# Top-p attention loop: the orders of three engines, and a split at column 1664

## What was changed

CE goes from 2400 to 1664, so ScalarE's passes have N - CE = 1663 columns in place of 927. VectorE signals the first guess of the next pair ahead of the two masked products, and the slope (now with a reciprocal on VectorE instead of a second power on GpSimd) lies between them. The second tile's row maximum and the moments of the next pair stand ahead of and behind the sort. On ScalarE the estimate of a pair comes ahead of the results of the pair before, and the two `result` evictions come behind the next logits. On TensorE the next logits lie between the transposes and the products of the pair before, and both adjacency products stand at the end of the round, on either side of the flag.

```diff
-    CE = 2400
+    CE = 1664
...
             def body(p, b):
                 for q in range(2):
                     if not is_first(p):
-                        products(p - 1, 1 - b, q)
+                        transposes(p - 1, 1 - b, q)
                     if not is_last(p):
                         logits(p + 1, q)
-                    mixed(p, q)
+                    if not is_first(p):
+                        products(p - 1, q)
+                mixed(p, 0)
                 pe.wait_ge(s_y, 2 * p + 1)
                 pe.wait_ge(s_open, p + 2)
...
                 op.then_inc(s_flag, 1)
+                mixed(p, 1)
...
             def body(p, b):
+                estimate(p, b, 0)
                 for q in range(2):
                     if not is_first(p):
                         results(p - 1, 1 - b, q)
-                    if q == 0:
-                        estimate(p, b, 0)
-                    if not is_first(p):
-                        result(p - 1, 1 - b, q)
+                        if q == 0:
+                            mixed(p - 1)
                     if not is_last(p):
                         logits(p + 1, 1 - b, q)
                     elif q == 0 and EVALS > 1:
                         estimate(p, b, 1)
+                    if not is_first(p) and q == 0:
+                        result(p - 1, 1 - b, 0)
                 if not is_last(p):
                     exponentials(p + 1, 1 - b)
-                mixed(p)
+                if not is_first(p):
+                    result(p - 1, 1 - b, 1)
...
-                signal(g, g.tensor_tensor(sg[:], s2[:], root[:], ALU.pow), s_sg, 2 * p + 1)
-                signal(g, g.tensor_tensor(rsg[:], s2[:], mroot[:], ALU.pow), s_sg, 2 * p + 2)
+                signal(g, g.tensor_tensor(sg[:], s2[:], root[:], ALU.pow), s_sg, p + 1)
...
             def first_guess(p, b):
-                v.wait_ge(s_sg, 2 * p + 2)
+                v.wait_ge(s_sg, p + 2)
                 own(v.scalar_tensor_tensor(far[:], sg[:], -1.28 * math.sqrt(2), far[:], ALU.mult, ALU.add))
                 signal(v, v.tensor_scalar(t[:, 0, :], far[:], -10.2, -0.01, ALU.max, ALU.min), s_t, (EVALS + 1) * p + 1)
-                v.wait_ge(s_sg, 2 * p + 3)
+
+            def slope(p, b):
+                own(v.reciprocal(rsg[:], sg[:]))
                 own(v.scalar_tensor_tensor(inv[:, b, :], rsg[:], 0.1755 / math.sqrt(2), S[:, b, :], ALU.mult, ALU.mult))
                 own(v.reciprocal(inv[:, b, :], inv[:, b, :]))
...
             def threshold(p, b):
                 v.wait_ge(s_flag, p + 1)
+                if not is_last(p):
+                    maximum(p + 1, 1 - b, 1)
                 settle(own, 2, both(b), lambda op: signal(v, op, s_open, p + 1))
                 if not is_last(p):
-                    maximum(p + 1, 1 - b, 1)
+                    moments(p + 1, 1 - b)
                 v.wait_ge(s_flag, p + 2)
...
                 threshold(p, b)
+                if not is_last(p):
+                    first_guess(p + 1, 1 - b)
                 masked(p, b, 0)
                 if not is_last(p):
-                    moments(p + 1, 1 - b)
+                    slope(p + 1, 1 - b)
                 masked(p, b, 1)
-                if not is_last(p):
-                    first_guess(p + 1, 1 - b)
```

More of the change, by code:

```diff
@@ L1356, in top_p_attention @@
         bend = st.sb("bend", [P, 2])
-        e, root, mroot = (st.sb(w, [P, 2]) for w in ("e", "root", "mroot"))
+        e, root = st.sb("e", [P, 2]), st.sb("root", [P, 2])
         below, above, thr, open_, hit, low, edge = (
@@ L1418, in logits, with transposes @@
                     pe.matmul(lg[:, c % 3, :CW], QT[:, (2 * p + q) * P:(2 * p + q + 1) * P], KT[:, j * CW:(j + 1) * CW], start=True, stop=True).then_inc(s_lg, 1)
-            def products(p, b, q):
+            def transposes(p, b, q):
                 u = 2 * p + q
@@ L1428, in products @@
                     op.then_inc(s_tr, 1)
+            def products(p, q):
+                u = 2 * p + q
                 pe.wait_ge(s_y, u + 1)
@@ L1452, in _ @@
             for q in range(2):
-                products(Q - 1, (Q - 1) % 2, q)
+                transposes(Q - 1, (Q - 1) % 2, q)
+                products(Q - 1, q)
         @st.block.scalar
@@ L1532, in _ @@
                 result(Q - 1, (Q - 1) % 2, q)
+            mixed(Q - 1)
             a.wait_ge(s_mix, Q)
@@ L1540, in _ @@
             own(g.memset(root[:], 0.5))
-            own(g.memset(mroot[:], -0.5))
             def spread_of(p):
                 g.wait_ge(s_s2, p + 2)
-                signal(g, g.tensor_tensor(sg[:], s2[:], root[:], ALU.pow), s_sg, 2 * p + 1)
-                signal(g, g.tensor_tensor(rsg[:], s2[:], mroot[:], ALU.pow), s_sg, 2 * p + 2)
+                signal(g, g.tensor_tensor(sg[:], s2[:], root[:], ALU.pow), s_sg, p + 1)
             def body(p, b):
@@ L1809, in _ @@
             first_guess(0, 0)
+            slope(0, 0)
             over_pairs(body)
```

## The computation

```python
def _top_p_attention(X, W1, W2, W3):
    q = X @ W1.T @ W2.T
    k = X @ W3.T
    probs = softmax(q @ k.T, axis=-1)
    idx = argsort(-probs, axis=-1)
    sp = take_along_axis(probs, idx, axis=-1)
    cs = cumsum(sp, axis=-1)
    keep_sorted = cs - sp < 0.9
    mask = zeros(probs.shape, bool).at[rows, idx].set(keep_sorted)
    A = probs * mask
    return A / maximum(A.sum(-1, keepdims=True), 1e-12)

for n in range(2):
    A = _top_p_attention(Xa, W1, W2, W3)
    Xf = R @ Xf
    Xa = A @ Xa
    Z = Z + Xf @ U1[n].T + Xa @ U2[n].T
```

## Where the time went without the edit

| what | value |
|---|---|
| time, median of 3 runs (lowest to highest) | 4197.45 us (4194.86 to 4202.59) |
| profiled execution: its own time / its span | 4194.63 us / 4192.9 us |
| busy over the span: PE, DVE, ACT, POOL | 3161.5, 3097.9, 2100.9, 441.2 us |
| 2500 to 2700 us (topp0): DVE, ACT, PE busy of 200 us | 180.83, 118.14, 169.59 us |
| 3500 to 3700 us (topp1): DVE, ACT, PE busy of 200 us | 180.91, 115.36, 144.11 us |
| masked product on DVE, L1772, one of 52 | 3684 ns |

### Profiler output for the unedited kernel

How to read it: one execution, slowest core, us unless ns; L and a number is a source line. 1 busy time by engine, 2 the same in 40 slices (tenths; PEclk the granted TensorE clock), 3 DMA queues, 4 the chain that set the end, 5 groups by cost and what they waited for, 6 DMA issues and landing times. The chain is left out here.

```text
span 4192.9 us, 53989 instructions
## 1 busy us (share of the span) xinstructions
PE 3161.5 (75%) x18163; PEld 2528.1 (60%) x18163; DVE 3097.9 (74%) x5415; ACT 2100.9 (50%) x3636; POOL 441.2 (11%) x283
## 2 busy tenths in 40 slices
PE   5996566667979858889999768877677477777575
PEld 4982222226867638889999446666565366556464
DVE  4765888882134459978888579988884899999894
ACT  3556555542010036668788455555453455655452
POOL 2000355550000000000000001110110010110010
PEclk7997898898989979999999989999899689889798
DMA  4970000004534336678888011111110011111111
GB/s 162 411 311 0 0 0 0 0 0 185 238 130 163 131 130 229 241 268 286 297 299 275 17 49 66 66 66 66 50 66 33 33 66 50 50 66 50 49 50 33
DMA packets 54060, 490.78 MB, mean 117 GB/s; under 512 B 9736, under 2 KB 16654, under 8 KB 27566
## 3 DMA queue, kind: packets, MB, share of 16 engines
q1 hardware_dynamic: 47008, 442.71, 28.7%
q10 hardware_dynamic: 6800, 45.04, 2.7%
HBM read 416.08 MB, written 71.64 MB: 116 GB/s over the span
## 5 line engine op out<-in xcount | busy, mean ns | idle before, releaser
L1427 PE MATMUL topp_ps<-ident,topp_E 128*128 128x128 f32 x1352 | 230.1, 333 | 295.5 <-DVE topp_rm L1775 293.1
L1427 PEld LDWEIGHTS topp_ps<-ident,topp_E 128*128 128x128 f32 x1352 | 199.7, 175 | 321.7 <-DVE topp_rm L1775 295.8
L1303 ACT ACTIVATE heads_PT<-heads_ps 128x512 f32<-128x512 f32 (+1 forms) x546 | 309.7, 567 | 119.3 <-PE heads_ps L1317 105.0
L1503 ACT ACTIVATE topp_PT<-topp_ps 128x512 f32<-128x512 f32 (+1 forms) x364 | 206.4, 567 | 322.4 <-PE topp_ps L1427 315.1
L832 PE MATMUL scan_y<-HT,ident 128*128 128x416 f32 x512 | 226.5, 567 | 133.0 <-POOL HT L848 127.7
L848 POOL TENSOR_TENSOR HT<-scan_H,scan_cs 128x832 f32<-128x832 f32 x128 | 254.3, 1986 | 612.1 <-DVE scan_H L894 612.1
L1407 PE MATMUL topp_mix<-topp_AT,SWl 128*128 128x256 f32 x1352 | 316.0, 393 | 1.4 <-DMA topp_AT<-adjT 1.4
L1317 PE MATMUL heads_ps<-ident,heads_L 128*128 128x128 f32 x2028 | 249.8, 283 | 82.5 <-DVE heads_L L1265 81.5
L1326 PE MATMUL heads_acc<-SW,heads_PT 128*128 128x128 f32 x2704 | 310.5, 275 | 0.0
L1326 PEld LDWEIGHTS heads_acc<-SW,heads_PT 128*128 128x128 f32 x2704 | 306.2, 192 | 0.0
L1239 DVE CUSTOM_DVE_ANT_0 heads_L<-heads_M,EP 128x3328 f32<-128x3328 bf16 x78 | 282.7, 3625 | 30.5 <-DMA heads_M<-masks 17.3
(11 more groups left out here) (391 smaller groups left out, 6482.5 us busy)
## 6 DMA issues: line engine op xcount, KB each, us to landing
topp_AT<-adjT SPq DMA_DIRECT2D x52, 1664.0 KB, 6.5
heads_row<-in_adj SPq DMA_DIRECT2D x27, 1663.5 KB, 8.1
adjT<-gcn_AT ACTq DMA_DIRECT2D x13, 3328.0 KB, 16.4
gcn_AT<-adjT SPq DMA_DIRECT2D x13, 3328.0 KB, 10.5
gat_AT<-adjT SPq DMA_DIRECT2D x13, 3328.0 KB, 10.5
heads_M<-masks SPq DMA_DIRECT2D x52, 832.0 KB, 6.4
gcn_row<-in_adj SPq DMA_DIRECT2D x25, 1663.5 KB, 13.6
XT<-in_adj SPq DMA_DIRECT2D x24, 1663.5 KB, 7.9
```

What stands on the lines that cost most here:

```text
L1303: signal(a, a.activation(PT[:, 4 * g:4 * g + n, :], ps[:, g, 0:n * P].rearrange("p (t w) -> p t w", w=P), ACT.Copy), s_ev, 7 * w + g + 1)
L1427: op = pe.transpose(ps[:, g % 3, r * P:(r + 1) * P], E[:, b, q, j * P:(j + 1) * P], k.ident[:])
```

## On the chip

About level: a run takes 0.2% more time than it did.

| what | before | after |
|---|---|---|
| time, median of 16 runs (lowest to highest) | 4197.77 us (4193.94 to 4202.59) | 4205.11 us (4199.26 to 4210.71) |
| profiled span | 4192.9 us | 4204.4 us |
| DVE, ACT, PE busy over the span | 3097.9, 2100.9, 3161.5 us | 3042.6, 2193.6, 3206.6 us |

The kernel became slower by a little: ratio 1.002, 95% interval 1.0012 to 1.0027. 4175 us had been forecast. VectorE did lose 55 us of busy time; the time did not follow.

A forecast was written before the change was run, and what follows sets the result against it. The prediction took VectorE's chain to bound the top-p loops: topp0's 12 rounds at 1.85 us gain 22 us, topp1 about zero, so 4197.5 - 22 = 4175 us, with 4160 to 4192 in 8 of 10 cases.

The forecast's parts named there:

- VectorE sets the pace: In the top-p loops VectorE is busy some 90% of a stretch, so only what shortens its chain counts.
- a pass on 1664 columns costs 0.77 us less: VectorE's estimate pass falls from 2400 to 1664 columns, saving 0.77 us a pass and 1.53 us for two.
- ScalarE's pass would take 1.67 us: ScalarE's estimate pass grows from 1058 ns for 927 columns to about 1.67 us, four passes 6.7 us.
- the first estimate would hide under the masked products: First estimate of a pair, 26 rounds: ScalarE's 6.7 us hide under the masked products, gaining about 1.85 us a round.
- some 8 us: First estimate: the guess goes out ahead of the masked products by this much, covering ScalarE's 6.7 us.
- 22 us were forecast for topp0: topp0's loop: 12 rounds at 1.85 us give a gain of 22 us.
- topp1 would come out at about zero: topp1's loop: the second estimate's 1.9 us loss a round eats what the first estimate gains there.
- the 9.6 us from tau to the maximum: topp1's second estimate: ScalarE ends last, so the maximum starts about 9.6 us after tau, before 7.75 us.
- 1.9 us had been set against: topp1's second estimate: a loss of 1.9 us a round, with nothing to hide ScalarE.
- The way to a slower kernel that the prediction named: ScalarE, evicting transposed tiles, reaches topp1's second estimate 4 us later in 12 rounds: 48 us, 4223 us; slower 0.08.

## Afterwards

### Why the prediction was wrong

In each round GpSimd makes tau, the guess of a row's threshold, with a power, and an estimate then sums the mass below tau: VectorE over the columns left of the split, ScalarE over the rest. topp1 makes two estimates a round, topp0 one.

The main cause of the outcome: with 1663 columns on ScalarE, the second estimate of topp1 ends on ScalarE, which starts it 2.75 us behind VectorE and then needs 6.7 us. From tau to the row maximum a round took 12.6 us in place of 7.75, while its first estimate gained about 1.85 us, and topp1's call, from its first estimate to the stage that follows, took 902.3 us after 872.5. These 29.8 us ate the 19.7 us that topp0's call gained (725.0 us after 744.7). With only the second estimate's split put back to column 2400 the kernel took 4175.31 us against 4198.80 us before; with the new orders alone, both splits at 2400, it took 4182.58 us.

- That VectorE sets the pace, and that a pass on 1664 columns costs 0.77 us less, was right: 1952 ns after 2719 ns. That ScalarE's pass would take 1.67 us was right: 1671 ns.
- That the first estimate would hide under the masked products and give about 1.85 us a round was right for the usual round of topp0: 53.95 us before, 52.1 us after. The step had slack: ScalarE began this estimate 5.2 us ahead of VectorE and not some 8 us, and was still done first. 22 us were forecast for topp0, and its call gained 19.7 us; in it are 4.0 us of shorter pauses of VectorE behind the branch that ends the sort and 4.8 us more at its end, neither of which was in the sum.
- That topp1 would come out at about zero was wrong. The step that failed is the 9.6 us from tau to the maximum of the second estimate, which took ScalarE to be ready when tau is. Where VectorE was made to wait for tau ahead of the masked products, so that ScalarE was in time, it took 9.85 us: the size of the passes had been priced rightly, and what was missing were the 2.75 us of lateness. So a round of topp1 lost 4.9 us at the second estimate, where 1.9 us had been set against the 1.85 us gained at the first.
- The lateness came from GpSimd, which the forecast had not looked at. The guess was moved to where the masked product starts, and the power behind it, which raises two values a row, took 4.12 us in 24 of 24 rounds where it takes 0.69 us otherwise; all that ScalarE does until the second estimate comes behind this power, which ended 3.4 us later for it. With VectorE made to wait for tau ahead of the masked products, all 65 powers took 0.69 us, ScalarE was in time in all 11 rounds measured, and the kernel took 4186.23 us.
- The trace of before had shown it, one instruction along. There the second of the two powers that make the roots of the spread ran beside the second masked product and took 3.99 us, while nobody waited for it, and a power that makes tau ran beside the row maximum and took 0.69 us:

```profile
3581.82 0.69 POOL L1545 TENSOR_TENSOR topp_sg<-topp_s,topp_root 128x2 f32<-128x2 f32 x1 [38.63 <-DVE topp_s L1578]
...
3582.34 3.69 DVE L1772 SCALAR_TENSOR_TENSOR topp_E<-topp_E,topp_thr 128x3327 f32<-128x3327 f32 x1
3582.59 3.99 POOL L1546 TENSOR_TENSOR topp_rsg<-topp_s,topp_mroot 128x2 f32<-128x2 f32 x1
...
3604.56 0.69 POOL L1552 TENSOR_TENSOR topp_tau<-topp_e,topp_t 128x2 f32<-128x2 f32 x1 [7.98 <-DVE topp_t L1625]
```

- In both kernels the held power ended 0.55 us after the masked product had ended (3582.59 + 3.99 against 3582.34 + 3.69 before), in 24 of 24 rounds each, whether it had begun 0.11 or 0.25 us behind that product. That looks like a power that waits for the pass to end, not like a slower one. Not every long VectorE pass holds it: beside the row maximum, which takes 3.62 us and reads the row once, where the masked product has the row at both of its inputs, a power begun 0.11 us behind it took 0.69 us in 12 of 12 rounds of the kernel before. The Trainium skill, "SBUF — State Buffer", section "Who interferes with whom", says that a VectorE instruction with two inputs from SBUF contends with a GpSimd instruction that reads SBUF, that the pair of ports they share is an exclusive lock, and that the order of issue decides which of the two blocks. The trace agrees in the time of the end and in the row maximum, with 0.69 us beside it; no run here separates the ports from another difference between these two passes.
- The way to a slower kernel that the prediction named, ScalarE reaching the second estimate late by its evictions, came true in kind, with 2.75 us in place of 4 and with the power as its cause. It had been given a chance of 0.08. That the kernel came out only 7 us slower has some luck in it: VectorE's pauses behind the branch in each round (39.9 us in all before, 26.9 us after) gave back 13 us that were not in the sum, 4 us in topp0 and 9 us in topp1, for a reason that no run here shows.
- The ends of the loops were not priced. topp0's end grew from 29.8 to 34.6 us: the second half of the adjacency product now stands between the flag and the last transposes, and there it also waited for its load. The timeline of the kernel after, in topp0's last pair:

```profile
3133.88 0.33 SPq L1393 DMA_DIRECT2D topp_AT<-adjT  x1
3139.09 3.68 DVE L1782 SCALAR_TENSOR_TENSOR topp_E<-topp_E,topp_thr 128x3327 f32<-128x3327 f32 x1 [0.98 <-DVE topp_some L1795]
...
3140.27 8.64 PE L1407 MATMUL topp_mix<-topp_AT,SWl 128*128 128x256 f32 x26 [2.42 <-DMA topp_AT<-adjT]
...
3149.19 1.04 PE L1427 MATMUL topp_ps<-ident,topp_E 128*128 128x128 f32 x8
```

  With VectorE waiting for tau first there was no wait for the load and this end took 28.9 us, but there VectorE paused 3.5 us in place of 0.98 ahead of the masked product, so the adjacency product had begun that much sooner. With both splits at 2400 there was no wait for the load either, and the end took 31.5 us. So the wait for the load went with either edit that sets ScalarE free sooner, and the rest, 1.7 us, would be the price of the product behind the flag, which was not tried by itself. topp1's end took 30.4 to 31.6 us in every kernel with the new orders, 28.1 us before; that part was not tried by itself either.
- With the second estimate at 2400 and tau waited for, both halves of the cause removed, the kernel took 4157.36 us, 0.9903 of the time before (0.9886 to 0.9919). It had been reckoned at 4149 us; the difference is about what longer pauses behind the branch cost in this kernel, and what makes a pause long stays open.

### What to carry to other kernels

A balance of work between two engines holds for one place: the same split gained where the second engine's part was started 5 us ahead and lost where both start together, so set it for each place by itself. When work is moved to begin earlier, follow the chain that feeds it through the idle engines too, and look in the old trace for what their instructions cost beside the one they will now run beside. An instruction that is long but that nobody waits for is a price that a new order may have to pay. And when stretches of two orders are compared, take ends that the new order does not move.

### What the runs showed of the hardware

A GpSimd power on 128x2 values took 0.69 us by itself, and 3.99 to 4.12 us when it was issued just behind the start of VectorE's masked product of 128x3327 (3.68 us, one tile as both inputs), ending about 0.55 us after that product in all 48 such cases of the kernels before and after. Beside the row maximum of 128x3327 (3.62 us, one input) it took 0.69 us in 12 of 12 cases. Waiting 0.35 us on VectorE, so that the power came first, gave the 3.4 us back.
